# Last node pass of a four-layer graph network: TensorE copies the message rows to PSUM and adds the shift there, GpSimd's addition is dropped

## What was changed

TensorE multiplies each `m` chunk with the identity into PSUM, in pieces of 512, 512, 512 and 64 columns, and adds `shift_row` to each piece with a second product from a row of ones. Two PSUM tensors of four banks each take turns. VectorE builds `shift_row` once (1 x 1600) and reads its third operation's operand from PSUM; its result still goes to the buffer of `m`. GpSimd has no work in the pass.

```diff
--- before.py
+++ after.py
@@ -2551,11 +2551,25 @@
         xin = [s.sb(f"xin{q}", [NP, NR, P]) for q in range(4)]
         loaded = [s.sem(f"loaded{q}") for q in range(4)]
         stored = [s.sem(f"stored{b}") for b in range(ahead.AHEAD)]
-        done, dve_step, pool_done = s.sem("done"), s.sem("dve_step"), s.sem("pool_done")
+        p_sum = [s.ps(f"p_sum{u}", (P, 4 * CE)) for u in range(2)]
+        shift_row = s.sb("shift_row", [1, NR * D])
+        done, dve_step, row_made, moved = s.sem("done"), s.sem("dve_step"), s.sem("row_made"), s.sem("moved")
         with nc.Block() as block:
             @block.tensor
             def _(pe):
                 Scope.clear_left(pe)
+                hold(pe, row_made, 1)
+                for i in range(c.NODE_CH):
+                    b, p = i % ahead.AHEAD, p_sum[i % 2]
+                    rows = ahead.sum[b][:].rearrange("p r f -> p (r f)")
+                    if i >= 2:
+                        hold(pe, done, i - 1)
+                    hold(pe, ahead.m_loaded[b], 16 * (i // ahead.AHEAD + 1))
+                    for lo in range(0, NR * D, CE):
+                        at = slice(lo, min(lo + CE, NR * D))
+                        pe.matmul(p[:, at], c.ident[:], rows[:, at], start=True, stop=False)
+                        ins = pe.matmul(p[:, at], c.ones_row[:], shift_row[:, at], start=False, stop=True)
+                    ins.then_inc(moved, 1)
 
             @block.sync
             def _(sp):
@@ -2578,23 +2592,18 @@
                 for b in range(ahead.AHEAD):
                     act.wait_ge(stored[b], 16 * (c.NODE_CH // ahead.AHEAD))
 
-            @block.gpsimd
-            def _(pool):
-                for i in range(c.NODE_CH):
-                    b = i % ahead.AHEAD
-                    pool.wait_ge(ahead.m_loaded[b], 16 * (i // ahead.AHEAD + 1))
-                    pool.tensor_tensor(ahead.sum[b][:], ahead.sum[b][:], over_rows(c.shift3[0:NP, :], NR), ALU.add).then_inc(pool_done, 1)
-
             @block.vector
             def _(dve):
                 step = Chain(dve, dve_step)
+                step(dve.tensor_copy(shift_row[:].rearrange("p (r f) -> p r f", f=D), over_rows(c.shift3[0:1, :], NR)))
+                dve.sem_inc(row_made, 1)
                 for i in range(c.NODE_CH):
                     x, r = xin[i % 4], ahead.sum[i % ahead.AHEAD][:]
                     dve.wait_ge(loaded[i % 4], 16 * (i // 4 + 1))
                     step(dve.tensor_tensor(x[:, :, D:P], x[:, :, D:P], over_rows(c.scale3[0:NP, :], NR), ALU.mult))
                     step(dve.tensor_tensor(x[:, :, 0:D], x[:, :, 0:D], x[:, :, D:P], ALU.add))
-                    dve.wait_ge(pool_done, i + 1)
-                    dve.tensor_tensor(r, r, x[:, :, 0:D], ALU.add).then_inc(done, 1)
+                    dve.wait_ge(moved, i + 1)
+                    dve.tensor_tensor(r, x[:, :, 0:D], p_sum[i % 2][:, 0:NR * D].rearrange("p (r f) -> p r f", f=D), ALU.add).then_inc(done, 1)
 
 
 class Common:
```

## What the kernel has to compute

```python
def _L3_gnn_ref(h, norm, weight, ..., gamma, beta, src, dst, rel_type):
    output, hstate = h, jnp.zeros_like(h)
    for _ in range(2):
        t = jnp.einsum('nd,rde->rne', output, weight)
        msg = t[rel_type, src] * norm[:, None]
        swh = jax.ops.segment_sum(msg, dst, num_segments=N_NODES)
        hstate = _gru_cell(swh, hstate, w_ih, w_hh, b_ih, b_hh)
        output = hstate
    mean = jnp.mean(output, axis=0)
    var = jnp.mean(jnp.square(output - mean), axis=0)
    return (output - mean) / jnp.sqrt(var + BN_EPS) * gamma + beta

x = x + _L0_gnn_ref(...)      # three layers before it
x = x + _L1_gnn_ref(...)
x = x + _L2_gnn_ref(...)
h = jnp.maximum(_layernorm(x, axis=-1), 0.0)
x = x + _L3_gnn_ref(h, ...)   # x and the result: (100000, 64) f32
```

## Baseline

| what | before |
| --- | --- |
| time, median of 3 runs | 6124.85 us (6123.36 to 6133.56) |
| time of the profiled execution | 6112.65 us |
| its span | 6110.9 us |
| VectorE busy in the span | 4738.5 us (78%) |
| GpSimd busy in the span | 4313.4 us (71%) |
| TensorE busy in the span | 4083.9 us (67%) |
| mean of one TensorE weight load of 128x128 in the stage before (line 2511) | 289 ns |
| first load of `xg` issued in the last pass | 5826.8 us |
| granted TensorE clock, slices 5 to 10 of 40 (611 to 1528 us) | 0.5 of full speed |
| granted TensorE clock, slices 11 to 16 of 40 (1528 to 2444 us) | 0.9 of full speed |

### One profiled run, no edit

The page is one execution under the profiler, slowest core; times in us unless marked ns, Lnnn a source line. Parts: engine busy times, 40 slices in busy tenths (PEclk is TensorE's granted clock), DMA queues, the critical chain, the costliest instruction groups (busy, mean ns, idle before and its releaser), DMA issues. The chain is left out here.

```text
span 6110.9 us, 85515 instructions
## 1 busy us (share of the span) xinstructions
PE 4083.9 (67%) x15111; PEld 2121.7 (35%) x15111; DVE 4738.5 (78%) x9072; ACT 3268.7 (53%) x5658; POOL 4313.4 (71%) x4877
## 2 busy tenths in 40 slices
PE   0102566655599997999977777775999677777700
PEld 0000222222244443666643333332444344444400
DVE  6887999999699997667756666665999676666689
ACT  1112555555477776888877777775776333333200
POOL 6777777777666664656547777776887577777763
PEclk9999955555699998999988888887999878888855
DMA  3442333323466666999944444442333233333388
GB/s 111 134 154 78 87 87 87 87 83 86 103 171 173 172 172 138 188 185 197 194 120 123 126 125 122 126 121 77 95 95 95 58 70 70 70 69 69 81 328 333
DMA packets 949963, 773.07 MB, mean 127 GB/s; under 512 B 661199, under 2 KB 727708, under 8 KB 945875
## 3 DMA queue, kind: packets, MB, share of 16 engines
q1 hardware_dynamic: 817197, 613.52, 34.4%
q0 software_dynamic: 125504, 131.83, 12.9%
q10 hardware_dynamic: 7174, 26.80, 1.1%
HBM read 472.43 MB, written 310.28 MB: 128 GB/s over the span
## 5 line engine op out<-in xcount | busy, mean ns | idle before, releaser
L224 ACT ACT_TABLE_LOAD x511 | 655.6, 1283 | 79.2 <-PEq L337 27.4
L1008 POOL DMA_INDIRECT l_rows<-x,l_num x392 | 444.4, 1134 | 150.0 <-issue 92.9
L1044 POOL DMA_INDIRECT m<-l2s_out,l2s_snum x392 | 396.3, 1011 | 135.8 <-issue 88.6
L1008 POOL DMA_INDIRECT l_rows<-eo,l_num x392 | 387.8, 989 | 146.8 <-issue 96.0
L1008 POOL DMA_INDIRECT l3a_rows<-m,l3a_num x392 | 411.3, 1049 | 106.2 <-issue 89.9
L1044 POOL DMA_INDIRECT xg<-l3b_out,l3b_snum x392 | 395.1, 1008 | 113.0 <-issue 89.7
L1044 POOL DMA_INDIRECT x<-l_out,l_snum x392 | 392.4, 1001 | 107.0 <-issue 91.5
L1248 POOL DMA_INDIRECT pre_src_rows<-in_x,all_idx_src x376 | 379.4, 1009 | 123.2 <-issue 123.2
L1008 POOL DMA_INDIRECT l_rows<-in_x,l_num x392 | 387.5, 988 | 106.6 <-issue 92.6
L1008 POOL DMA_INDIRECT l3b_rows<-g_rows,l3b_num x392 | 387.2, 988 | 106.2 <-issue 91.2
L1008 POOL DMA_INDIRECT l2s_rows<-vc_rows,l2s_num x392 | 383.3, 978 | 106.2 <-issue 93.4
(11 more groups left out here) (419 smaller groups left out, 13636.9 us busy)
## 6 DMA issues: line engine op xcount, KB each, us to landing
l_far<-far_d SPq DMA_DIRECT2D x196, 256.0 KB, 3.5
xg<-l2s_bg_row SPq DMA_DIRECT2D x97, 512.0 KB
dl_xin<-xg SPq DMA_DIRECT2D x31, 1600.0 KB, 10.7
l2s_bg_x<-x SPq DMA_DIRECT2D x97, 260.0 KB, 2.9
x<-ts_row SPq DMA_DIRECT2D x31, 812.5 KB
l_keep<-keep_d SPq DMA_DIRECT2D x196, 128.0 KB, 7.0
xs<-l_xT SPq DMA_DIRECT2D x98, 256.0 KB
hs<-l_hT SPq DMA_DIRECT2D x98, 256.0 KB
```

The lines of the kernel that those rows point to most:

```text
L224: act.add_instruction(mybir.InstLoadActFuncSet(name=nc.get_next_instruction_name(), ins=[], outs=[], act_func_set_id=which))
L1008: pool.indirect_dma_start(self.buf[k.q][:, j, at:at + w], None, table, bass.IndirectOffsetOnAxis(ap=self.num[k.q][:, m, j:j + 1], axis=0)) ...
L1044: pool.indirect_dma_start(self.table, bass.IndirectOffsetOnAxis(ap=self.num[k.q][:, j:j + 1], axis=0), self.out[k.q][:, j, 0:self.cols], N ...
```

## Timing with the edit

The kernel now needs 2.5% more time.

| | before | after |
| --- | --- | --- |
| time, median of 4 runs each | 6125.14 us | 6279.07 us |
| range of the runs | 6123.36 to 6133.56 us | 6271.1 to 6289.18 us |
| ratio, 95% interval | | 1.0249 (1.0231 to 1.0267) |
| profiled execution: its time, its span | 6112.65, 6110.9 us | 6281.7, 6279.9 us |
| first load of `xg` issued | 5826.8 us | 5845.0 us |

The kernel is 2.5% slower, 154 us. The last pass alone is 434.9 - 284.1 = 150.8 us longer, so it holds practically the whole loss; the 18 us by which it starts later lie ahead of the change, and the profiled execution of the kernel before was itself 12 us under its median.

The account below looks back on a forecast made before the run. VectorE bounds the last pass (273 us), then the DMA engines: 240 us plus about 6 us first load and 10 us last chunk, about 257 us, ending 27 us earlier. Forecast 6098 us, between 6083 and 6117 us.

Parts of the forecast that it names:

- VectorE bounds the pass, and its operations are short where GpSimd is idle: Last pass: VectorE's three operations sum to 273 us; about 1.8 us each with GpSimd idle, against means of 2.6 to 3.3 us.
- The DMA engines are the next limit: Last pass after the change: some 96 MB at 400 GB/s take 240 us, so the pass takes about 257 us.
- TensorE's cost per chunk, "7.0 us or 3.9 us, hidden at either clock": Last pass: 6.25 products per chunk cost 7.0 us (low clock) or 3.9 us (high), under the DMA engines' 8.0 us.
- The clock: TensorE in the last pass: new work hidden at either clock, narrowly at the low one of 0.50.
- VectorE reads its last operand from PSUM at about the same price: Last pass: VectorE's third operation was to cost about the same from PSUM as from SBUF.
- The exposed weight loads: Last pass, half clock: eight exposed loads of about 0.3 us, 9.5 us per chunk, about 6155 us; slower by over 0.2%: 0.07.

## Looking back

### Why the prediction was wrong

The main cause of the measured outcome: the change adds the shift with products that span a single row of TensorE (ones x shift row), between products that span 128. With them TensorE was granted only 0.50 of its clock through the whole pass, though it was busy without a break, and the products also stood further apart. It needed 13.2 us per chunk. 32 chunks make 424 us, where the whole pass took 284.1 us before. With the same number of products and columns, but the shift taken from 128 rows, the granted clock was 0.94, the pass took 242.4 us, and the kernel 6094.13 us: 185 us less than the changed kernel, and 0.9929 (0.9912 to 0.9946) of the kernel before. Two further runs tie this to the row count. 128-row weights that are zero but for one row of ones gave 6088.8 us; a single row of the identity as weights gave 6272.24 us (one run). In the pass only 1 and 128 rows were tried, and the one-row products always took turns with 128-row ones, so how many rows are enough, and what one-row products alone would get, stays open.

Step by step:

- **VectorE bounds the pass, and its operations are short where GpSimd is idle: right.** At the 1.8 us of the undisturbed last window its 96 operations come to 173 us in place of 273 us. They took 175 us, all at 1.82 us each. With GpSimd's addition done by VectorE as a fourth operation, and no TensorE, the four still took 1.82 us each at 426 GB/s, so DMA traffic had not been the reason. GpSimd's additions had been: before, 65 of VectorE's 96 operations took 1.8 us, one 2.3 us and 30 from 5.0 to 5.2 us, and each of those 30 ended 1.68 us after one of GpSimd's additions did. So they waited for the addition to end; what in the chip made them wait, no run shows.
- **The DMA engines are the next limit: right, a little low.** I sized it as 400 GB/s and 257 us of pass. In the four runs in which TensorE did not stand in the way the DMA engines moved 426 to 427 GB/s from 5920 to 6040 us, and the pass took 240.5 to 248.0 us.
- **TensorE's cost per chunk, "7.0 us or 3.9 us, hidden at either clock": the step that failed.** The counts were misread. A 32-bit product is issued once and stands here as two instructions: a product issued for each of 98 chunks had a count of 196. The 1.13 us and 0.63 us that I took for a 512-column product were those of one of its two instructions, which moreover overlap (2.05 us for the two of 1.13 us). In the run with the shift from 128 rows one product took 1.71 us at clock 0.50 and 0.86 us at 1.00, start to start. For a chunk's 3200 columns that is 6.25 x 1.71 = 10.7 us or 6.25 x 0.86 = 5.4 us, against 7.6 to 7.7 us for the DMA engines (242.4 us / 32, and 3.28 MB at 426 GB/s). So TensorE is hidden at the high clock alone, and everything hung on a clock to which I had given no weight. The kernel before already had a warning: a whole product of the very line that gave 1.13 us lasted 2.05 us there.
- **The clock: not weighed.** I took it that either level would do. The profile before gave no ground to count on the high one: the same stage, with TensorE busy 61 us of 100 both times, had 1.00 from 600 to 700 us and 0.50 from 800 to 900 us. (The two ranges in the table of the kernel before start a slice too early: the clock was 0.96 from 611 to 764 us and 0.50 from there to 1528 us, then 0.68 to 1681 us and 0.98 to 2444 us.) In the changed kernel, 60 us busy of 60 were granted 0.50 for over 400 us. In the run with the shift from 128 rows TensorE had been idle for 23 us before its first product, the clock was 0.50 from 5871 to 5876 us and 1.00 from 5877 to 5882 us, with TensorE busy throughout. In the changed kernel TensorE had been idle for 22 us, was then as busy, and the clock stayed at 0.50, so what counted was more than being busy.
- **VectorE reads its last operand from PSUM at about the same price: right.** 1.82 us, as from SBUF.
- **The exposed weight loads: named and priced about right, on a base that was too low.** I gave eight exposed loads at half clock as the strongest way to end slower, at 7.1 + 8 x 0.3 = 9.5 us per chunk and 6155 us. The clock did stay at 0.50, and the spacing did widen by about one load: each 512-column product took 2.00 us where a 128-row one took 1.71 us at the same clock, and its weight loads started with it and no longer 0.85 us ahead. Over a chunk the widening was 13.2 - 10.7 = 2.5 us, as priced. The base was the misread one, 10.7 us in place of 7.1 us.

What the shares of the loss are: at clock 0.50 without the 0.29 us, a chunk would cost TensorE about 10.7 us and the pass at least 32 x 10.7 = 342 us (an estimate from the 1.71 us spacing), 58 us more than the 284.1 us before. So a clock of 0.50 alone makes the kernel slower, and the wider spacing adds 32 x 2.5 = 80 us of the 93 us that are left of the 434.9 us. What the exposure alone would cost at the full clock was not tried in this pass, but an earlier stage of the kernel before shows its size. Its granted clock was 1.00, and a product over 16 rows stood between 128-row ones (timeline: start, length, what):

```profile
2003.43 1.12 PE L1645 MATMUL l_p_g<-l_eaT,all_w_e 16*128 16x512 f32 x2
2004.48 1.12 PE L808 MATMUL l_n_p_var<-l_n_sq,all_w_mean 128*128 128x512 f32 x2
2005.44 1.02 PE L1650 MATMUL l_p_g<-l_hT,all_w_lr 128*128 128x512 f32 x2
2006.30 0.60 PE L1659 MATMUL l_p_xT<-all_ident,l_rows 128*128 128x128 f32 x4
```

Start to start the 16-row product took 1.05 us, the next one 0.96 us, and the one after that 0.86 us. At 0.19 us for each of a chunk's eight products that is 1.5 us on top of 5.4 us, an estimate of 6.9 us and still less than the 7.6 us of the DMA engines. By this estimate the low clock decides, and the exposure alone would have stayed hidden.

That the time forecast, 6098 us, is near what the 128-row variant measured (6094.13 us) does not save the forecast: it rested on a TensorE price that was too low by about a third, and said nothing of the clock that decides.

### What to carry to other kernels

Before work is moved to an idle TensorE, take its price from start-to-start spacings of whole products, not from the mean of one recorded instruction, and compare the count with how often the product was issued. Give a broadcast over a row of ones all 128 rows (the tile repeated, or zero rows below the one that counts): it has the same number of columns, and here it made 185 us of difference. And look first for the simplest way to the same floor: a fourth operation on VectorE, with no TensorE at all, reached 6095.68 us, as fast within the noise as TensorE with 128-row products (6094.13 us). Its pass took 248.0 us against 242.4 us. With TensorE's help the pass waits for the DMA engines at 427 GB/s, and with four operations VectorE is nearly the limit itself, busy for 234 us.

### What the runs showed of the hardware that was not expected

- Alternating 128-row and one-row 32-bit products kept the granted clock at 0.50 for over 400 us of unbroken work, whether the one-row weights were ones or a row of the identity. 128-row products alone, in the same place, got 0.94 when TensorE was busy 48 us of 60, and 0.72 when it was busy 38 us of 60.
- The same alternation spaced 512-column products 2.00 us apart at clock 0.50, against 1.71 us for 128-row products that followed one another at the same clock. The difference is about one weight load (0.29 to 0.31 us), and in the trace the loads start with their product and not ahead of it. A 16-row product between 128-row ones, at clock 1.00, was spaced 1.05 us from the next, against 0.86 us for a 128-row one. No run took the loads alone away. The clock of that stage stayed at 1.00 (2000 to 2300 us), so products over fewer than 128 rows do not bring the low clock wherever they stand.
- A VectorE operation of 128 x 1600 that started while one of GpSimd's additions ran ended 1.67 to 1.69 us after that addition did, in all 31 cases of the pass before. Thirty of them took 5.0 to 5.2 us in place of 1.82 us, and one 2.3 us. Of the three operations of VectorE here the middle one waited (GpSimd's ends at 5903.95 + 4.08 = 5908.03 us, VectorE's at 5904.53 + 5.17 = 5909.70 us):

```profile
5902.79 1.82 DVE L2597 TENSOR_TENSOR ahead_sum<-ahead_sum,dl_xin 128x1600 f32<-128x1600 f32 x1
...
5903.95 4.08 POOL L2586 TENSOR_TENSOR ahead_sum<-ahead_sum,all_shift 128x1600 f32<-128x1600 f32 x1 [2.87 <-DMA ahead_sum<-m]
5904.53 5.17 DVE L2594 TENSOR_TENSOR dl_xin<-dl_xin,all_scale 128x1600 f32<-128x1600 f32 x1
...
5909.74 1.83 DVE L2595 TENSOR_TENSOR dl_xin<-dl_xin 128x1600 f32<-128x1600 f32 x1
```
